# Reciprocal of the softmax sums in place: a matmul and four vector pieces instead of two trips through DRAM

## The chip, the core and the metric

The kernel runs on one core of a Trainium2 chip. The metric is the device time of one launch in microseconds (us). Engines are named as the profile names them: PE (matrix), DVE (vector), ACT (scalar), POOL (GpSimd) and SP, which here only issues DMAs.

## The reference

Sixteen images of 64 channels and 64 x 64 pixels pass through two layers.

```
x   = leaky(conv3x3(leaky(conv3x3(x))))            # convolutions
x1  = mamba(x)                                     # state-space scan along the 4096 pixels
q,k = w_q x1, w_k x1 ;  v = w_v x1                 # 32, 32 and 64 channels
out_s = softmax(q^T k) v                           # attention over 4096 pixels
out_c = softmax(xc xc^T) x1 ,  xc = w_cam x1       # attention over 64 channels
out = x1 + w_bn [out_c ; out_s]
```

The change touches one step of `softmax(q^T k) v`: the weighted sums of v have to be divided, pixel by pixel, by the sum of the exponentials.

## The kernel before

After the convolutions (some 840 us) everything runs in one pipeline whose unit is a **tick** `T`. There are 128 ticks to an image. In a tick, one group of the scan of an image, one step of the spatial attention of the image before, and one step of a search for row maxima (needed before the exponentials) stand beside each other. All engines run through the ticks in order, and each engine's work in a tick has a fixed order written in the code. A value passes from engine to engine by a semaphore. No engine can be far ahead: PE writes into a ring `RB` of four PSUM banks, and each use of a bank waits until the use four places earlier has been read by ACT or DVE (`take_bank`).

In a tick with everything in it, DVE does `dbu` (L1110, a product of two tiles in SBUF, into PSUM), the scan (L1120), what the tick's number asks for, and `max` (L1062, with a read of its accumulator). ACT does two exponentials (L972), `dA` (L978), `carry` (L983) and `gains` (L920), which `max` needs. PE does four score matmuls (L854, L856), the products with v (L865), two search matmuls (L805: `dif` for ACT, `max` for DVE), and in turn the sums (L879) or the reduction of states (L890). POOL multiplies the scan's result (L1227).

Attention goes by **quarters** of an image, 1024 queries in 32 ticks. Queries lie in two halves of 512, the first in partitions 0 to 63 of the accumulator `ACC`, the second in 64 to 127. The sums of the exponentials lie in a bank `DEN` in four blocks of 32 equal rows (even and odd steps, first and second half of the queries), since the matmul with a matrix of ones writes 32 rows. `ended(T - n)` is true `n` ticks behind the end of a quarter; that tick is called tick n here. At a quarter's end:

- tick 0: DVE copies `ACC` into `accs` (L1191); tick 1: ACT copies `DEN` into `dens` (L991).
- ticks 2 and 3: SP stores one row of each block to DRAM (L753) and loads the 4 x 512 values back, spread over 128 partitions (`dq`, L758).
- tick 5: DVE adds even and odd (L1196) and takes the reciprocal (L1197), of 128 x 8 values.
- ticks 6 and 7: SP stores them (L763) and loads them back, each half repeated over 64 partitions, into `rinv` (L769).
- tick 10: DVE multiplies `accs` by `rinv` (L1201); tick 13: DVE adds the channel attention and x1 (L1086); tick 14: SP stores the output.

There are 64 quarters. The first ends in tick 192; the scan's last tick is 2047, so 58 quarters have all of ticks 0 to 10 beside the scan, and six end after it.

Of the kernel before, what the change touches and what calls it, by code (L numbers as in the profile page):

```python
# [23 lines left out]
P = 128  # L24
# [10 lines left out]
CHUNK = 512  # L35
# [4 lines left out]
BLOCK = 32  # L40
# [26 lines left out]
C_END = C_SUM + GPB * BLOCK  # L67
SPREAD = CHUNK // P
# [30 lines left out]
class Span:  # L99
# [85 lines left out]
    def small_uses(self, T):  # L185
# [12 lines left out]
        done = self.ended(T - 13)  # L198
        if done:
            ev.append(("res", done))  # L200
# [30 lines left out]
def build(nc, x, w1, b1, w2, b2, w_in, cw, cb, w_dt_t, w_dt, dt_b, w_bc, a_log, skip, w_out,  # L231
# [5 lines left out]
    den_d = nc.dram_tensor("den_d", [4, CHUNK], F32, kind="Internal").ap()  # L237
    rin_d = nc.dram_tensor("rin_d", [2, CHUNK], F32, kind="Internal").ap()
# [4 lines left out]
    with ExitStack() as top:  # L243
        banks = [top.enter_context(nc.psum_tensor(f"bank{i}", [P, 512], F32)) for i in range(8)]
        convolutions(nc, banks, x, w1, b1, w2, b2, seq_d)
        pipeline(nc, banks, seq_d, (x1_d, parts_d, kx_d, vt_d, spread_d, bc_d, den_d, rin_d), w_in, cw, cb, w_dt_t,
# [143 lines left out]
def pipeline(nc, banks, seq_d, scratch, w_in, cw, cb, w_dt_t, w_dt, dt_b, w_bc, a_log, skip,  # L390
             w_out, w_out_t, w_cam_t, w_qk_t, w_v, w_bn1_t, w_bn2_t, consts, out):
    x1_d, parts_d, kx_d, vt_d, spread_d, bc_d, den_d, rin_d = scratch
    RB, (DBU, ACC, DEN, YPS) = banks[0:RING], banks[RING:]
    AUX = RB[0]
    with ExitStack() as ctx:
# [64 lines left out]
        dq = sb("dq", [P, 4, SPREAD])  # L460
        rq = sb("rq", [P, 2, SPREAD])
        rinv = sb("rinv", [P, CHUNK])
# [17 lines left out]
        with nc.Block() as block:  # L480
# [32 lines left out]
            def _(act):  # L513
# [17 lines left out]
                   cmax cexp catt_in nm3_in nm_row acc_in den_in st_den ld_den rec_in st_rin ld_rin st_out dstep""".split()  # L531
        S = {n: sem(n) for n in names}

        def span(j, images, tail, i):
# [37 lines left out]
            for T in range(sched.first, sched.last):  # L572
# [31 lines left out]
                for n, offset in (("max_in", TURN - 2), ("nm3_in", TURN), ("nm_row", TURN + 1), ("acc_in", MAIN + KT),  # L604
                                  ("den_in", MAIN + KT + 1),
                                  ("st_den", MAIN + KT + 2), ("ld_den", MAIN + KT + 3), ("rec_in", MAIN + KT + 5),
                                  ("st_rin", MAIN + KT + 6), ("ld_rin", MAIN + KT + 7), ("st_out", MAIN + KT + END), ("ld_x", MAIN + 15)):
# [17 lines left out]
            with nc.Block() as block:  # L625
                @block.sync
                def _(sp):
# [28 lines left out]
                    for T in range(first, last):  # L656
# [92 lines left out]
                        quarter = sched.ended(T - 2)  # L749
                        if quarter:  # L750
# [3 lines left out]
                        quarter = sched.ended(T - 3)  # L754
                        if quarter:
                            wait(sp, "st_den", quarter, 16)
                            wait(sp, "rec_in", sched.before(quarter))
                            issued(sp.dma_start(dq[:], den_d.rearrange("r (p j) -> p r j", j=SPREAD)), "ld_den")  # L758
                        quarter = sched.ended(T - 6)
                        if quarter:  # L760
                            wait(sp, "rec_in", quarter)
                            wait(sp, "ld_rin", sched.before(quarter), 32)
                            issued(sp.dma_start(rin_d.rearrange("h (p j) -> p h j", j=SPREAD), rq[:]), "st_rin")  # L763
                        quarter = sched.ended(T - 7)
                        if quarter:
                            wait(sp, "st_rin", quarter, 16)
                            wait(sp, "st_out", sched.before(quarter), 32)
                            for h in range(2):
                                issued(sp.dma_start(rinv[CH * h:CH * (h + 1), :],  # L769
                                                    rin_d[h].partition_broadcast(CH)), "ld_rin")  # L770
# [517 lines left out]
```

## Time and profile before

| | before |
|---|---|
| device time, median of 3 runs (lowest, highest) | 9215.23 us (9213.91, 9217.29) |
| the profiled execution's own time | 9213.91 us |
| its span, first to last instruction | 9212.1 us |
| PE busy | 8300.6 us (90%) |
| DVE busy | 7227.8 us (78%) |
| ACT busy | 6259.7 us (68%) |
| POOL busy | 3220.5 us (35%) |

The span lies 1.8 us below the execution's own time. Busy shares are averages over the convolutions, the 2048 ticks with the scan and the last ticks without it. A group of instructions is named by engine, line and tiles (output<-inputs).

### The profile page before, as it was taken

Reading aid. Unit: us, or ns where it says so; the run is one execution under the profiler, and the core shown is the slowest. Engines: PE = TensorE matmul, PEld = TensorE weight load, DVE = VectorE, ACT = ScalarE, POOL = GpSimd, SP = SyncE. Lnnn points to the kernel's source line nnn. Section 1 sums busy time; section 2 is a strip of 40 time slices with the busy share of each in tenths; the row PEclk is TensorE's granted clock in tenths of the full one; section 3 lists DMA queues with packets and bytes.
Section 4 is the critical chain, followed back from the end, with each engine's and each line's share of the span. In section 5 each row is a group of like instructions: output and inputs, shape, how many; then the busy total and the mean of one; then the engine's idle time right before and its main releaser. Section 6 shows DMA issues by size and latency. Waiting matters only on the chain. (4 is left out here: it accounts for less than half of the span.)

```text
span 9212.1 us, 136561 instructions
## 1 busy us (share of the span) xinstructions
PE 8300.6 (90%) x39494; PEld 2179.4 (24%) x39494; DVE 7227.8 (78%) x10984; ACT 6259.7 (68%) x12381; POOL 3220.5 (35%) x2315
## 2 busy tenths in 40 slices
PE   7885259999999999999999999999999999999999
PEld 2221012222222222222222222222222222222222
DVE  1114898988888888888898888888898888888821
ACT  1112457777777777777777777777777777777754
POOL 0002443433443434333343344343343434433300
PEclk9997669999999999999999999999999999999999
DMA  5545886777777777767777777777777777777610
GB/s 88 87 81 125 210 203 178 190 179 179 181 182 187 184 184 182 190 174 183 180 185 181 186 180 182 188 182 177 181 185 180 190 179 187 181 177 182 154 30 10
DMA packets 867860, 1529.57 MB, mean 166 GB/s; under 512 B 403304, under 2 KB 436784, under 8 KB 867120
## 3 DMA queue, kind: packets, MB, share of 16 engines
q1 hardware_dynamic: 864048, 1520.67, 68.0%
q8 instruction: 298, 4.88, 0.2%
q14 instruction: 442, 3.62, 0.2%
q10 hardware_dynamic: 3072, 0.40, 0.0%
HBM read 1326.60 MB, written 176.95 MB: 163 GB/s over the span
## 5 line engine op out<-in xcount | busy, mean ns | idle before, releaser
L1227 POOL TENSOR_TENSOR hst<-hst,cbc 128x512 f32<-128x512 f32 x2048 | 2839.3, 1387 | 4640.2 <-ACT carry L983 4019.7
L972 ACT ACTIVATE pr<-bank 128x512 f32<-128x512 f32 x4096 | 2224.0, 597 | 1049.8 <-PE bank L856 944.5
L1120 DVE TENSOR_TENSOR_SCAN hst<-dA,carry,bank 128x512 f32<-128x512 f32 x1792 | 2293.9, 1280 | 64.0
L865 PE MATMUL bank<-pr,vt 128*64 128x512 f32 x8192 | 2212.0, 618 | 0.0
L1062 DVE CUSTOM_DVE_ANT_0 gains<-bank,gains 128x512 f32<-128x512 f32 x2048 | 1405.7, 686 | 855.1 <-ACT gains L920 830.5
L1110 DVE TENSOR_TENSOR bank<-lanes,bbc 128x512 f32<-128x512 f32 x2048 | 1679.6, 820 | 76.8 <-DMA lanes<-spread_d 33.1
L854 PE MATMUL bank<-s1q,s1k 128*128 128x512 bf16 x4096 | 1572.6, 384 | 178.7 <-ACT pr L972 139.4
L978 ACT ACTIVATE dA<-lanes,small 128x512 f32<-128x512 f32 x2048 | 1489.5, 727 | 240.7 <-DMA lanes<-spread_d 149.4
L805 PE MATMUL bank<-s1kx,s1q 128*128 128x512 bf16 x4096 | 1338.8, 389 | 284.8 <-DVE mxp L1062 246.0
L856 PE MATMUL bank<-t2q,t2k 128*128 128x512 bf16 x4096 | 1554.4, 379 | 0.0
L920 ACT ACTIVATE gains<-bank 128x512 f32<-128x512 f32 x2048 | 1234.3, 603 | 188.7 <-PE bank L805 182.4
L879 PE MATMUL bank<-pr,ones 128*32 128x512 f32 x8192 | 1091.0, 605 | 0.0
L805 PEld LDWEIGHTS bank<-s1kx,s1q 128*128 128x128 bf16 x4096 | 275.3, 97 | 2108.8 <-issue 1120.1
L854 PEld LDWEIGHTS bank<-s1q,s1k 128*128 128x128 bf16 x4096 | 396.9, 97 | 1558.4 <-issue 876.6
L890 PE MATMUL bank<-hst,cst 128*32 128x512 f32 x4096 | 570.4, 630 | 89.0 <-POOL hst L1227 89.0
L865 PEld LDWEIGHTS bank<-pr,vt 128*64 128x64 f32 x8192 | 405.2, 135 | 870.1 <-issue 869.4
L362 ACT ACTIVATE biased<-bank,bias 128x512 f32<-128x512 f32 x128 | 87.9, 687 | 639.5 <-PE bank L349 639.5
L856 PEld LDWEIGHTS bank<-t2q,t2k 128*128 128x128 bf16 x4096 | 402.2, 98 | 323.4 <-issue 100.2
L349 PE MATMUL bank<-xpad,w1tap 128*64 128x512 f32 x1536 | 348.4, 617 | 110.5 <-DMA xpad<-in_x 110.5
L1136 DVE SCALAR_TENSOR_TENSOR cacc<-xin,small,cacc 128x512 f32<-128x512 f32 x384 | 343.9, 895 | 92.1 <-ACT cacc L1004 91.7
L983 ACT COPY carry<-hst 128x1 f32<-128x1 f32 x1792 | 343.3, 192 | 0.0
L373 DVE SCALAR_TENSOR_TENSOR ypad<-biased 64x512 f32<-64x512 f32 x64 | 43.8, 685 | 375.7 <-ACT biased L362 375.7
(108 smaller groups left out, 6030.5 us busy)
## 6 DMA issues: line engine op xcount, KB each, us to landing
lanes<-spread_d SPq DMA_DIRECT2D x2048, 512.0 KB, 5.3
seqt<-seq_d SPq DMA_DIRECT2D x256, 128.0 KB, 4.5
spread_d<-dsp SPq DMA_DIRECT2D x128, 256.0 KB, 2.0
spread_d<-usp SPq DMA_DIRECT2D x128, 256.0 KB, 2.0
bbc<-bc_d SPq DMA_DIRECT2D x128, 256.0 KB, 3.3
cbc<-bc_d SPq DMA_DIRECT2D x128, 256.0 KB, 3.9
xpad<-in_x SPq DMA_DIRECT2D x64, 256.0 KB, 6.4
ypad<-ypad SPq DMA_DIRECT2D x128, 128.0 KB, 2.8
```

Source lines behind the costliest of these rows:

```text
L805: mm = nc.tensor.matmul(bank[:].rearrange("p (c n) -> p c n", n=HALF), s1q[:, q, nt * P:(nt + 1) * P], keys[:, 2 * mc:2 * (mc + 1), 1 if k ...
L854: nc.tensor.matmul(bank[:], s1k[:, t * P:(t + 1) * P], s1q[:, q, cols], start=True, stop=False)
L856: nc.tensor.matmul(bank[:], t2k[:, t * P:(t + 1) * P], t2q[:, q, cols], start=False, stop=True).then_inc(S["ring_full"], 1)
L865: mm = nc.tensor.matmul(ACC[CH * h:CH * (h + 1), :], vt[:, t, :], pr[:, T % PRING, h, :], start=t == 0, stop=t == KT - 1)
L879: mm = nc.tensor.matmul(DEN[o:o + 32, :], ones[:], pr[:, (2 * p + par) % PRING, h, :], start=t == 1, stop=t == KT - 1, tile_position=(0, o))
L920: nc.scalar.activation(gains[:, k % 2, :], bank_of(e)[:], ACT.Relu).then_inc(S["act_took"], 1)
L972: nc.scalar.activation(pr[:, T % PRING, h, :], bank_of(("S", T, h))[:], ACT.Exp).then_inc(S["p_full"], 1)
L978: nc.scalar.activation(dA[:, (T + 1) % 2, :], lanes[:, (T + 1) % SLOTS, 0, :], ACT.Exp, scale=amat[:, g:g + 1]).then_inc(S["da_in"], 1)
L1062: nc.vector.tensor_tensor_reduce(out=gains[:, k % 2, :], in0=bank[:], in1=gains[:, k % 2, :], scale=1.0, scalar=LOWEST, op0=ALU.add, op1=A ...
L1110: nc.vector.tensor_tensor(DBU[:], lanes[:, T % SLOTS, 1, :], bbc[:, sl % 2, :], ALU.mult).then_inc(S["dbu_in"], 1)
L1120: nc.vector.tensor_tensor_scan(hst[:, T % HRING, :], dA[:, T % 2, :], DBU[:], carry[:, g:g + 1] if sl % CHUNKS else 0.0, ALU.mult, ALU.add ...
L1227: nc.gpsimd.tensor_tensor(h, h, cbc[:, (T - 1) // GROUPS % 2, :], ALU.mult).then_inc(S["hc_in"], 1)
```

## The change

The two trips through DRAM go, with their four tiles and five semaphores. In their place:

- a constant matrix, 128 columns more in `cst`: column `col` has a one in row 0 and row 64 (first half of the columns) or in row 32 and row 96 (second half);
- tick 3: PE multiplies it with `dens` (a new use "den" of the ring, 128 x 512 in float32). It adds even and odd and repeats each half over 64 partitions. ACT copies the bank back into `dens`;
- ticks 4, 5, 8 and 10: DVE takes the reciprocal of 128 columns of `dens` in place, on all 128 partitions. `rinv` is now another name for `dens`.

```diff
-C_END = C_SUM + GPB * BLOCK
-SPREAD = CHUNK // P
+C_DEN = C_SUM + GPB * BLOCK
+C_END = C_DEN + P
...
+    for col in range(P):
+        half = col // CH
+        c[32 * half, C_DEN + col] = 1
+        c[64 + 32 * half, C_DEN + col] = 1
...
-        done = self.ended(T - 13)
-        if done:
-            ev.append(("res", done))
+        for lag, name in ((3, "den"), (13, "res")):
+            done = self.ended(T - lag)
+            if done:
+                ev.append((name, done))
...
-        dq = sb("dq", [P, 4, SPREAD])
-        rq = sb("rq", [P, 2, SPREAD])
-        rinv = sb("rinv", [P, CHUNK])
+        rinv = dens
...
-                            wait(sp, "den_in", quarter)
-                            wait(sp, "ld_den", sched.before(quarter), 16)
-                            issued(sp.dma_start(den_d, dens[0:P:32, :]), "st_den")
...
-                            issued(sp.dma_start(dq[:], den_d.rearrange("r (p j) -> p r j", j=SPREAD)), "ld_den")
...
-                            issued(sp.dma_start(rin_d.rearrange("h (p j) -> p h j", j=SPREAD), rq[:]), "st_rin")
...
-                                issued(sp.dma_start(rinv[CH * h:CH * (h + 1), :],
-                                                    rin_d[h].partition_broadcast(CH)), "ld_rin")
...
+                        elif kind == "den":
+                            wait(pe, "den_in", c)
+                            mm = nc.tensor.matmul(bank[:], cst[:, C_DEN:C_DEN + P], dens[:], start=True, stop=True)
...
+                        elif kind == "den":
+                            dst, src = dens[:], bank[:]
...
-                            wait(act, "st_den", sched.before(done), 16)
+                            taken(act, ("res", sched.before(done)))
                             wait(act, "den", ((T - 1) // 2 - 1,))
                             nc.scalar.copy(dens[:], DEN[:]).then_inc(S["den_in"], 1)
...
-                        done = sched.ended(T - 5)
-                        if done:
-                            wait(dve, "ld_den", done, 16)
-                            wait(dve, "st_rin", sched.before(done), 16)
-                            link(nc.vector.tensor_tensor(rq[:], dq[:, 0:2, :], dq[:, 2:4, :], ALU.add))
-                            nc.vector.reciprocal(rq[:], rq[:]).then_inc(S["rec_in"], 1)
-                        done = sched.ended(T - 10)
-                        if done:
-                            wait(dve, "ld_rin", done, 32)
-                            link(nc.vector.tensor_tensor(accs[:], accs[:], rinv[:], ALU.mult))
+                        for part, lag in enumerate((4, 5, 8, 10)):
+                            done = sched.ended(T - lag)
+                            if done:
+
+                                cols = slice(part * P, (part + 1) * P)
+                                taken(dve, ("den", done))
+                                link(nc.vector.reciprocal(rinv[:, cols], dens[:, cols]))
+                                if part == 3:
+                                    link(nc.vector.tensor_tensor(accs[:], accs[:], rinv[:], ALU.mult))
```

`link` makes DVE wait until its own instruction has ended. Where the rows stand in each engine's order: first DVE in ticks 4 and 5, before (L1102 is `ysb`, L1110 `dbu`, L1120 the scan, L1146 the gate `u`, the two L1062 rows one `max`).

```order
L1102 SCALAR_TENSOR_TENSOR ysb<-u,small,bank 128x512
L1110 TENSOR_TENSOR bank<-lanes,bbc 128x512
L1120 SCALAR_TENSOR_TENSOR hst<-dA,carry,bank 128x512
L1062 ISA gains,mxp<-bank,gains 128x512
L1062 ISA mxp 128x1
L1110 TENSOR_TENSOR bank<-lanes,bbc 128x512
L1120 SCALAR_TENSOR_TENSOR hst<-dA,carry,bank 128x512
L1146 SCALAR_TENSOR_TENSOR u<-u,cacc 128x512
L1196 TENSOR_TENSOR rq<-dq 128x8
L1197 RECIPROCAL rq<-rq 128x8
L1062 ISA gains,mxp<-bank,gains 128x512
L1062 ISA mxp 128x1
```

The same place in the changed kernel, whose line numbers are its own:

```order
L1084 SCALAR_TENSOR_TENSOR ysb<-u,small,bank 128x512
L1092 TENSOR_TENSOR bank<-lanes,bbc 128x512
L1102 SCALAR_TENSOR_TENSOR hst<-dA,carry,bank 128x512
L1180 RECIPROCAL dens<-dens 128x128
L1044 ISA gains,mxp<-bank,gains 128x512
L1044 ISA mxp 128x1
L1092 TENSOR_TENSOR bank<-lanes,bbc 128x512
L1102 SCALAR_TENSOR_TENSOR hst<-dA,carry,bank 128x512
L1128 SCALAR_TENSOR_TENSOR u<-u,cacc 128x512
L1180 RECIPROCAL dens<-dens 128x128
L1044 ISA gains,mxp<-bank,gains 128x512
L1044 ISA mxp 128x1
```

A reciprocal of 128 x 128 stands ahead of `max` in tick 4 and in tick 5, where the two small instructions stood. Next DVE in tick 10, before:

```order
L1110 TENSOR_TENSOR bank<-lanes,bbc 128x512
L1120 SCALAR_TENSOR_TENSOR hst<-dA,carry,bank 128x512
L1179 TENSOR_TENSOR rest<-x1c,head 64x768
L1201 TENSOR_TENSOR accs<-accs,rinv 128x512
L1062 ISA gains,mxp<-bank,gains 128x512
L1062 ISA mxp 128x1
```

And in the changed kernel:

```order
L1092 TENSOR_TENSOR bank<-lanes,bbc 128x512
L1102 SCALAR_TENSOR_TENSOR hst<-dA,carry,bank 128x512
L1161 TENSOR_TENSOR rest<-x1c,head 64x768
L1180 RECIPROCAL dens<-dens 128x128
L1182 TENSOR_TENSOR accs<-accs,dens 128x512
L1044 ISA gains,mxp<-bank,gains 128x512
L1044 ISA mxp 128x1
```

The last reciprocal stands between `rest` and the product. In tick 8 one stands in the same way behind the difference L1174 and ahead of `max`. Last, PE in tick 3 and at the start of tick 4, before (L865 the products with v, L805 the search, L890 the reduction, L854 and L856 the scores):

```order
L865 MATMUL bank<-pr,vt 64x512 x2
L805 MATMUL bank<-s1kx,s1q 128x512 x2
L890 MATMUL bank<-hst,cst 32x512 x4
L854 MATMUL bank<-s1q,s1k 128x512
L856 MATMUL bank<-t2q,t2k 128x512
```

And in the changed kernel:

```order
L845 MATMUL bank<-pr,vt 64x512 x2
L782 MATMUL bank<-s1kx,s1q 128x512 x2
L870 MATMUL bank<-hst,cst 32x512 x4
L795 MATMUL bank<-dens,cst 128x512
L834 MATMUL bank<-s1q,s1k 128x512
L836 MATMUL bank<-t2q,t2k 128x512
```

One float32 matmul stands ahead of the scores of tick 4, and takes a place of its own in the ring.

## Rows read from the trace of the kernel before

**Rows 1.** The page: busy us of each engine (share of the span) xinstructions.

```profile
PE 8300.6 (90%) x39494; PEld 2179.4 (24%) x39494; DVE 7227.8 (78%) x10984; ACT 6259.7 (68%) x12381; POOL 3220.5 (35%) x2315
```

**Rows 2.** Busy time by stretch (start:end, length, engines, clock, DMA): the overlapped quarters.

```profile
1480.00:8650.00 7170.00, 6767.15 (x32610) 1739.42 (x32606) 6325.31 (x9658) 5498.05 (x10973) 2861.95 (x2065) 1.00 0.73 182
```

**Rows 3.** The chain that ended last (start us, us, what), from 8257 on.

```profile
8257.61 1.06 PE bank L828 x2
...
8381.12 0.09 DVE rq L1196
...
8382.11 0.39 PE bank L805
```

**Rows 4.** Groups by line and shape: count, busy us, mean ns, idle before.

```profile
L1201 DVE TENSOR_TENSOR accs<-accs,rinv 128x512 f32<-128x512 f32 x64 | 100.0, 1563 | 12.2 <-DMA rinv<-rin_d 10.4
...
L991 ACT COPY dens<-bank 128x512 f32<-128x512 f32 x64 | 38.8, 606 | 2.2 <-PE bank L879 2.2
...
L1197 DVE RECIPROCAL rq<-rq 128x8 f32<-128x8 f32 x64 | 13.0, 203 | 2.2
...
L1196 DVE TENSOR_TENSOR rq<-dq 128x8 f32<-128x8 f32 x64 | 9.9, 155 | 10.5 <-DMA dq<-den_d 10.5
...
L1211 DVE RECIPROCAL cst<-cst 64x1 f32<-64x1 f32 x16 | 2.5, 155 | 40.0 <-ACT catt L1038 40.0
```

**Rows 5.** Timeline (start us, us, instruction, idle before), ticks 4 to 6 of a quarter.

```profile
3987.70 1.08 ACT L972 ACTIVATE pr<-bank 128x512 f32<-128x512 f32 x2 [1.63 <-PE bank L856]
...
3989.35 0.70 DVE L1110 TENSOR_TENSOR bank<-lanes,bbc 128x512 f32<-128x512 f32 x1
3989.44 0.60 ACT L920 ACTIVATE gains<-bank 128x512 f32<-128x512 f32 x1
...
3990.09 1.28 DVE L1120 TENSOR_TENSOR_SCAN hst<-dA,carry,bank 128x512 f32<-128x512 f32 x1
...
3991.14 1.28 POOL L1234 TENSOR_TENSOR ysb<-ysb,zs 128x512 f32<-128x512 f32 x1
...
3991.28 0.67 DVE L1062 CUSTOM_DVE_ANT_0 gains<-bank,gains 128x512 f32<-128x512 f32 x1
...
3991.87 1.10 DVE L1110 TENSOR_TENSOR bank<-lanes,bbc 128x512 f32<-128x512 f32 x1
...
3994.20 0.74 DVE L1146 SCALAR_TENSOR_TENSOR u<-u,cacc 128x512 f32<-128x512 f32 x1
...
3994.87 0.15 DVE L1196 TENSOR_TENSOR rq<-dq 128x8 f32<-128x8 f32 x1
...
3995.18 0.69 DVE L1062 CUSTOM_DVE_ANT_0 gains<-bank,gains 128x512 f32<-128x512 f32 x1
...
3995.79 0.70 DVE L1110 TENSOR_TENSOR bank<-lanes,bbc 128x512 f32<-128x512 f32 x1
...
3995.93 0.39 PE L805 MATMUL bank<-s1kx,s1q 128*128 128x512 bf16 x1 [0.67 <-DVE mxp L1062]
```

**Rows 6.** Timeline, DVE in tick 21 of that quarter and the start of 22.

```profile
4053.69 1.09 DVE L1110 TENSOR_TENSOR bank<-lanes,bbc 128x512 f32<-128x512 f32 x1
...
4056.70 0.68 DVE L1062 CUSTOM_DVE_ANT_0 gains<-bank,gains 128x512 f32<-128x512 f32 x1
...
4057.32 0.69 DVE L1110 TENSOR_TENSOR bank<-lanes,bbc 128x512 f32<-128x512 f32 x1
```

**Rows 7.** Timeline, ticks 8 to 11 of that quarter.

```profile
4006.94 0.69 DVE L1062 CUSTOM_DVE_ANT_0 gains<-bank,gains 128x512 f32<-128x512 f32 x1
...
4011.40 0.69 DVE L1062 CUSTOM_DVE_ANT_0 gains<-bank,gains 128x512 f32<-128x512 f32 x1 [0.52 <-ACT gains L920]
...
4014.19 1.98 POOL L1227 TENSOR_TENSOR hst<-hst,cbc 128x512 f32<-128x512 f32 x1 [0.33 <-DVE hst L1120]
...
4015.06 1.66 DVE L1201 TENSOR_TENSOR accs<-accs,rinv 128x512 f32<-128x512 f32 x1
...
4017.37 1.40 DVE L1110 TENSOR_TENSOR bank<-lanes,bbc 128x512 f32<-128x512 f32 x1
...
4017.51 0.61 PE L805 MATMUL bank<-s1kx,s1q 128*128 128x512 bf16 x2 [1.15 <-DVE mxp L1062]
```

**Rows 8.** Timeline, the end of the last quarter.

```profile
9191.18 0.58 ACT L991 COPY dens<-bank 128x512 f32<-128x512 f32 x1 [2.25 <-PE bank L879]
...
9200.96 0.69 DVE L1201 TENSOR_TENSOR accs<-accs,rinv 128x512 f32<-128x512 f32 x1 [5.23 <-DMA rinv<-rin_d]
```

More of the change, by code:

```diff
@@ L236, in build @@
     kx_d = nc.dram_tensor("kx_d", [IMAGES, 2, QDIM, L], BF16, kind="Internal").ap()
-    den_d = nc.dram_tensor("den_d", [4, CHUNK], F32, kind="Internal").ap()
-    rin_d = nc.dram_tensor("rin_d", [2, CHUNK], F32, kind="Internal").ap()
     bc_d = nc.dram_tensor("bc_d", [2, 2 * D_STATE, CHUNK], F32, kind="Internal").ap()
@@ L245, in build @@
         convolutions(nc, banks, x, w1, b1, w2, b2, seq_d)
-        pipeline(nc, banks, seq_d, (x1_d, parts_d, kx_d, vt_d, spread_d, bc_d, den_d, rin_d), w_in, cw, cb, w_dt_t,
+        pipeline(nc, banks, seq_d, (x1_d, parts_d, kx_d, vt_d, spread_d, bc_d), w_in, cw, cb, w_dt_t,
                  w_dt, dt_b, w_bc, a_log, skip, w_out, w_out_t, w_cam_t, w_qk_t, w_v, w_bn1_t,
@@ L391, in pipeline @@
              w_out, w_out_t, w_cam_t, w_qk_t, w_v, w_bn1_t, w_bn2_t, consts, out):
-    x1_d, parts_d, kx_d, vt_d, spread_d, bc_d, den_d, rin_d = scratch
+    x1_d, parts_d, kx_d, vt_d, spread_d, bc_d = scratch
     RB, (DBU, ACC, DEN, YPS) = banks[0:RING], banks[RING:]
@@ L530, in pipeline @@
                    pv den ld_kx0 ld_kx1 ld_kx2 ld_kx3 ld_k0 ld_k1 ld_k2 ld_k3 ld_q0 ld_q1 ld_q2 ld_q3 ld_x max_in
-                   cmax cexp catt_in nm3_in nm_row acc_in den_in st_den ld_den rec_in st_rin ld_rin st_out dstep""".split()
+                   cmax cexp catt_in nm3_in nm_row acc_in den_in st_out dstep""".split()
         S = {n: sem(n) for n in names}
@@ L604, in span @@
                 for n, offset in (("max_in", TURN - 2), ("nm3_in", TURN), ("nm_row", TURN + 1), ("acc_in", MAIN + KT),
-                                  ("den_in", MAIN + KT + 1),
-                                  ("st_den", MAIN + KT + 2), ("ld_den", MAIN + KT + 3), ("rec_in", MAIN + KT + 5),
-                                  ("st_rin", MAIN + KT + 6), ("ld_rin", MAIN + KT + 7), ("st_out", MAIN + KT + END), ("ld_x", MAIN + 15)):
+                                  ("den_in", MAIN + KT + 1), ("st_out", MAIN + KT + END), ("ld_x", MAIN + 15)):
                     quarter = sched.quarter_at(T, offset)
@@ L748, in _ @@
                                                     image_of(x1_d, a)[:, o:o + CHUNK]), "ld_x")
-                        quarter = sched.ended(T - 2)
-                        if quarter:
-                            wait(sp, "den_in", quarter)
-                            wait(sp, "ld_den", sched.before(quarter), 16)
-                            issued(sp.dma_start(den_d, dens[0:P:32, :]), "st_den")
[L754 to L757, printed above, removed]
-                            issued(sp.dma_start(dq[:], den_d.rearrange("r (p j) -> p r j", j=SPREAD)), "ld_den")
[L759 to L762, printed above, removed]
-                            issued(sp.dma_start(rin_d.rearrange("h (p j) -> p h j", j=SPREAD), rq[:]), "st_rin")
[L764 to L768, printed above, removed]
-                                issued(sp.dma_start(rinv[CH * h:CH * (h + 1), :],
-                                                    rin_d[h].partition_broadcast(CH)), "ld_rin")
                         quarter = sched.ended(T - END)
@@ L946, in small_use @@
                         bank = bank_of(e)
-                        h = c % 4 if kind == "z" else c % 2
+                        h = 0 if kind == "den" else c % 4 if kind == "z" else c % 2
                         if kind == "xin":
```

## The prediction, as it stood before the changed kernel had run

> **What bounds the kernel now.** The page's first part comes first: PE is busy 90% of the span, DVE 78% [rows 1]. That points to PE, and to room on DVE; but it averages over stages. The busy time of the stretch with quarters ended beside the scan gives DVE 6325.3 of 7170 us, 88%, at PE's full clock [rows 2]. DVE's 12% of idle time is some 15 us in the 124 us of a quarter (the count is 32 ticks: 7170 us over 58 quarters is 123.6 us). The question is then in which ticks that idle time lies, and the chain and the timeline tell it. Followed back from the end, the chain changes engine inside a quarter. In ticks 2 to 5 it stays on DVE and passes through the small addition L1196; from there `max` of tick 5 releases a search matmul, and the chain goes on on PE [rows 3]. The timeline of another quarter shows the same: from the scan of tick 4 to `dbu` of tick 6 DVE has no idle time in front of any instruction, and PE's L805 of tick 6 has waited 0.67 us for `max` [rows 5]. Behind tick 5 PE and ACT lead, DVE waits for ACT 0.52 us before `max` of tick 9; in tick 10 DVE leads again, and PE waits 1.15 us for its `max` [rows 7].
>
> There is a built-in trial of what DVE's time is worth there. Tick 21 is tick 5 without L1196 and L1197. From `dbu` to the next `dbu` tick 5 takes 3995.79 - 3991.87 = 3.92 us [rows 5], tick 21 takes 4057.32 - 4053.69 = 3.63 us [rows 6]. The difference, 0.29 us, is the cost of the two: L1196 starts 0.31 us ahead of `max` [rows 5]. Nothing of it was hidden.
>
> **The price of a reciprocal of 128 columns.** No row shows one. Two rows show small ones: 155 ns for one column, 203 ns for 8; an addition of 8 columns takes 155 ns [rows 4]. The slope is 48 / 7 = 6.9 ns a column, and the addition, 48 ns cheaper with 8 columns, says the same. With it, 128 columns take 155 + 127 x 6.9 = 1.03 us, and with the wait for its own end (L1196 of 0.15 us is followed 0.19 us later) 1.07 us. The bounds: if the 48 ns were another fixed cost, 128 columns at the pace of `max` (512 in 0.69 us) would take 0.2 + 0.17 = 0.37 us; at the other end 1.25 us, if the slope between so few columns is a fifth too low. I take 1.07, as two rows agree on the slope. The Trainium skill has a rule here ("VectorE: DVE Perf Modes", First, the fixed hardware budget): the reciprocal divides iteratively with a repeat count of 8. At its 0.96 GHz that is 8.3 ns a column and an estimate of 1.2 us for 128, against the 6.9 ns of the rows; by it the sum below would be some 40 us higher.
>
> **The change part by part**, for a quarter that ends beside the scan.
>
> *Tick 3, PE and ACT.* The float32 matmul of 128 x 512 costs what L828's costs on the chain: 1.06 us for its two passes [rows 3]. The scores of tick 4 stand behind it, so the exponentials, `dA`, `carry` and `gains` of tick 4 come 1.06 us later. ACT's copy of the bank (0.61 us, as L991 [rows 4]) falls into the 1.63 us in which ACT waits for those scores [rows 5]. Is the 1.06 us covered? `gains` of tick 4 ends at 3990.04 and `max` takes it at 3991.28 [rows 5]: 1.24 us of cover, and 1.07 more from the reciprocal ahead of it. PE itself meets its 0.67 us of waiting in tick 6, which the reciprocals lengthen by 1.8. So it costs nothing; without the reciprocals' delay it would cost 1.06 - 0.67 = 0.4 us. The ring gets one use more, so `dif` of tick 4 waits for `max` of tick 3, which by then is read.
>
> *Tick 4.* The reciprocal stands between scan and `max`, where DVE is never idle: +1.07 us. Against it, `dbu` of tick 5 takes 1.10 us instead of 0.69 because POOL's L1234 runs beside it until 3992.42; 1.07 us later it would be clear of that, but may meet POOL's next product. I take 0 for this, with 0.4 either way.
>
> *Tick 5.* +1.07, and the two small instructions go: -0.31. Net +0.76 us. What waits behind is `max`, and for it PE's L805 and all of tick 6. Both delays reach PE in full, 1.83 us.
>
> *Tick 8.* +1.07 us ahead of `max`. In tick 9 DVE has 0.52 us of idle time [rows 7], which takes up that much: +0.55 us, on DVE's side of tick 10.
>
> *Tick 10.* +1.07 us between `rest` and the product, and PE waits for `max` behind them. Here something comes back. The product takes 1.66 us at 4015.06, beside POOL's L1227 of 1.98 us [rows 7]; with POOL still, in the last quarter, 0.69 us [rows 8]. `dbu` of tick 11 shows the same with 1.40 us [rows 7]. The new reciprocal has one input and would run in part of POOL's time, and what follows would meet less of it. Two such meetings are worth 0.97 + 0.71 us at most, and a shift of everything by 0.5 us can make new ones with POOL's next products. I take -0.5 us, between 0 and -1. The Trainium skill's rule is ("GPSIMD Engine Reference", 1. Specifications) that POOL contends with DVE's instructions of two SBUF inputs or of a two-port mode. The product agrees with it, 1.66 against 0.69 us; whether the reciprocal counts among the others no run here shows yet.
>
> *Sum:* 1.07 + 0.76 + 0.55 + 1.07 - 0.5 = 2.95 us, times 58 = 171 us. The 4 transfers that go were off this path: DVE's product waited for `rinv` 10.4 us in all 64 quarters [rows 4], of which 5.23 us are the last one's [rows 8], so in nearly all of them SP's part was done in time.
>
> *The six quarters without the scan.* DVE has nothing to do there, PE leads: the matmul costs 1.06 us in five of them, +5 us. In the last, the chain from the end of `dens` (9191.76) to the product's start (9200.96) was 9.2 us [rows 8]. It becomes 1.06 for the matmul, 0.6 for ACT's copy, 4 x 1.07 for the reciprocals and about 0.3 for three handovers, 6.2 us: -3 us.
>
> *Total:* 171 + 5 - 3 = 173 us on the profiled execution's own 9213.91 us, which is 9387 us; the median of the runs is 1.3 us above that execution, so **9388 us**.
>
> **The range.** Low, per quarter, with 1.0 us for a reciprocal: tick 4 0.6, tick 5 0.7, ticks 8 and 10 together 0.5 with the whole relief, sum 1.8 us, 104 us in all, 9321. High: reciprocals of 1.25 us add 0.72, and no relief from POOL 0.5: 4.2 us, 242 us in all, 9460. I narrow this to 9450, since both at once are unlikely, and widen the low end to 9300, as an idle stretch may take up more than the one in tick 9.
>
> **The rivals.**
>
> *A. PE is the bound, DVE's room takes the reciprocals.* For it: 90% against 78% [rows 1], and 15 us of idle time in a quarter for 4 us of work. Then the matmul costs 1.06 us in each of 64 quarters and the tail gives 3 back: +65 us, 9280. Against it: ticks 5 and 21, where 0.3 us of DVE's time cost 0.3 us [rows 5, 6].
>
> *B. The reciprocal is short.* At 0.37 + 0.04 us each: tick 4 +0.4, tick 5 +0.1, tick 8 covered, tick 10 +0.4, less 0.5 to 1 from POOL. The net is between +0.4 and -0.1 us; I take 0.1, +6 us in 58 quarters, +5 for the five matmuls, and -6 in the last quarter, where 3 us of reciprocals fall away against the forecast. That is no change, 9220. Against it stand the two small reciprocals.
>
> *C. Faster: POOL's share of the port decides.* If the reciprocals are short and push DVE's two-input instructions out of POOL's products, the product gives 0.97 us, `dbu` of tick 11 0.71, `dbu` of tick 5 0.41, against 0.9 us of short reciprocals on the path: -1.2 us a quarter, -70 us, 9145. The place is ticks 5, 10 and 11. It decides from where a reciprocal costs less than some 0.8 us, since three of them stand on the path, less 0.31 for what goes. For it speaks the 1.66 us product; against it the slope again, and that PE's wait of 0.67 us leaves room for no more than what DVE gains there.
>
> **Chances.** The forecast 0.80, A 0.08, B 0.07, C 0.05. A measurement of this kernel can tell about 0.2% (18 us) from no change. Forecast and A are slower: 0.88; B 0.07 the same; C 0.05 faster. The range leaves out A, B and C.
>
> **What would show it.** The reciprocal's group: 256 instructions of some 1.03 us; under 0.6 the forecast falls. `dbu` to `dbu` of tick 4 goes from 2.52 us (3989.35 to 3991.87) to about 3.6, of tick 5 from 3.92 to about 4.7. PE's wait for `max` in tick 6 grows from 0.67 to 1.4 us. The product of tick 10 is well under 1.66 us in most quarters, or the relief was not there. No idle time of DVE stands before a reciprocal of the overlapped quarters. If a quarter grows by 1 us only, A was right; if by 4, the relief was missing and the idle time of tick 9 moved too.

## The result, and the profile after

The changed kernel takes 9445.57 us (median of 6 runs, 9440.51 to 9454.93); the kernel before took 9214.59 us beside it (6 runs, 9213.59 to 9217.29). The ratio is 1.0251, with a 95% interval of 1.0239 to 1.0265: slower, by 231 us. The forecast was 9388 us and 173 us more; the time lies inside the range, close to its upper end.

The page of the changed kernel, busy us of each engine, answers to [rows 1]:

```profile
PE 8334.9 (88%) x38977; PEld 2213.4 (23%) x39622; DVE 7490.6 (79%) x11112; ACT 6298.8 (67%) x12445; POOL 3166.4 (34%) x2315
```

DVE is busy 263 us longer, and the kernel takes 231 us more.

The groups by line and shape of the changed kernel (count | busy us, mean ns | idle before), which answer to [rows 4]:

```profile
L1180 DVE RECIPROCAL dens<-dens 128x128 f32<-128x128 f32 x256 | 241.7, 944 | 16.8 <-ACT dens L945 12.9
...
L1182 DVE TENSOR_TENSOR accs<-accs,dens 128x512 f32<-128x512 f32 x64 | 44.3, 692 | 2.2
```

A reciprocal of 128 columns takes 944 ns in the mean. Nearly all of the idle time ahead of them (12.9 of 16.8 us) lies in the quarters without the scan. The product, 1563 ns in the mean before [rows 4], is down to 692 ns: 55.7 us less in all. L1196 and L1197, 22.9 us [rows 4], are gone. Of DVE's 263 us, 163 us are the reciprocals less the product's gain and these two. The other 100 us are longer times of instructions that the change did not touch.

Where in a quarter the time lies shows from `dbu` to `dbu`, as the prediction measured it. The means over the 57 quarters whose 32 ticks all lie beside the scan, worked out from the starts of `dbu` in both timelines:

| ticks | before, us | after, us | difference | forecast |
|---|---|---|---|---|
| 4 | 2.50 | 3.49 | +0.99 | +1.07 |
| 5 to 7 | 11.57 | 12.18 | +0.61 | +0.76 |
| 8, 9 | 8.62 | 9.85 | +1.23 | +0.55 |
| 10, 11 | 8.56 | 8.84 | +0.28 | +0.57 |
| 12, 13 | 7.38 | 8.17 | +0.80 | 0 |
| whole quarter | 125.08 | 129.04 | +3.97 | +2.95 |

3.97 us in 58 quarters are 230 of the 231 us. From the start of the scan's last tick to the end it is 491.1 us before and 491.7 after. (All other ticks together differ by under 0.1 us.)

The timeline of the changed kernel (start us, us, engine, line, instruction, idle before), some rows of DVE, POOL and PE in ticks 4 to 11 of one quarter:

```profile
4068.52 0.93 DVE L1180 RECIPROCAL dens<-dens 128x128 f32<-128x128 f32 x1
4069.04 1.27 POOL L1215 TENSOR_TENSOR ysb<-ysb,zs 128x512 f32<-128x512 f32 x1
...
4072.10 1.04 DVE L1128 SCALAR_TENSOR_TENSOR u<-u,cacc 128x512 f32<-128x512 f32 x1
...
4074.65 1.23 DVE L1092 TENSOR_TENSOR bank<-lanes,bbc 128x512 f32<-128x512 f32 x1
...
4074.79 0.39 PE L782 MATMUL bank<-s1kx,s1q 128*128 128x512 bf16 x1 [1.34 <-DVE mxp L1044]
...
4085.80 0.95 DVE L1180 RECIPROCAL dens<-dens 128x128 f32<-128x128 f32 x1
...
4089.75 1.38 POOL L1208 TENSOR_TENSOR hst<-hst,cbc 128x512 f32<-128x512 f32 x1 [4.26 <-ACT carry L965]
4090.03 1.64 DVE L1150 SCALAR_TENSOR_TENSOR dsp<-dtx,em 128x512 f32<-128x512 f32 x1
...
4091.60 0.68 DVE L1044 CUSTOM_DVE_ANT_0 gains<-bank,gains 128x512 f32<-128x512 f32 x1
...
4092.21 1.38 DVE L1092 TENSOR_TENSOR bank<-lanes,bbc 128x512 f32<-128x512 f32 x1
...
4092.34 0.39 PE L782 MATMUL bank<-s1kx,s1q 128*128 128x512 bf16 x1 [1.43 <-DVE mxp L1044]
...
4096.91 0.69 DVE L1182 TENSOR_TENSOR accs<-accs,dens 128x512 f32<-128x512 f32 x1
4097.14 1.59 POOL L1208 TENSOR_TENSOR hst<-hst,cbc 128x512 f32<-128x512 f32 x1 [2.43 <-ACT carry L965]
...
4098.25 1.03 DVE L1092 TENSOR_TENSOR bank<-lanes,bbc 128x512 f32<-128x512 f32 x1
...
4098.39 0.61 PE L782 MATMUL bank<-s1kx,s1q 128*128 128x512 bf16 x2 [1.85 <-DVE mxp L1044]
```

Three things are to be seen. PE's wait for `max` in tick 6 is 1.34 us where it was 0.67 [rows 5], in tick 11 1.85 where it was 1.15 [rows 7]. Before `max` of tick 9 (4091.60) DVE no longer has the 0.52 us of idle time of [rows 7]: the reciprocal of tick 8 and a longer `dsp` took it. And POOL meets other instructions: the product is clear of it, but `dsp` of tick 9 takes 1.64 us and `dbu` of tick 10 takes 1.38.

### The profile page after: what moved, and what is told of

It reads as the page before. It is cut to its first block and busy times, and to the rows that moved or that the text cites. A ratio compares the mean times of both kernels' runs of the same rounds, so it can differ in the third digit from the quotient of the medians.

```text
span 9443.9 us, 135784 instructions
## 1 busy us (share of the span) xinstructions
PE 8334.9 (88%) x38977; PEld 2213.4 (23%) x39622; DVE 7490.6 (79%) x11112; ACT 6298.8 (67%) x12445; POOL 3166.4 (34%) x2315
## 5 line engine op out<-in xcount | busy, mean ns | idle before, releaser
L1208 POOL TENSOR_TENSOR hst<-hst,cbc 128x512 f32<-128x512 f32 x2048 | 2807.6, 1371 | 4892.0 <-ACT carry L965 4289.1
L1102 DVE TENSOR_TENSOR_SCAN hst<-dA,carry,bank 128x512 f32<-128x512 f32 x1792 | 2294.0, 1280 | 64.0
L1092 DVE TENSOR_TENSOR bank<-lanes,bbc 128x512 f32<-128x512 f32 x2048 | 1707.5, 834 | 79.9 <-DMA lanes<-spread_d 35.2
L834 PE MATMUL bank<-s1q,s1k 128*128 128x512 bf16 x3451 | 1330.8, 386 | 138.7 <-ACT pr L954 96.9
```

Source lines behind the costliest of these rows:

```text
L834: nc.tensor.matmul(bank[:], s1k[:, t * P:(t + 1) * P], s1q[:, q, cols], start=True, stop=False)
L1092: nc.vector.tensor_tensor(DBU[:], lanes[:, T % SLOTS, 1, :], bbc[:, sl % 2, :], ALU.mult).then_inc(S["dbu_in"], 1)
L1102: nc.vector.tensor_tensor_scan(hst[:, T % HRING, :], dA[:, T % 2, :], DBU[:], carry[:, g:g + 1] if sl % CHUNKS else 0.0, ALU.mult, ALU.add ...
L1208: nc.gpsimd.tensor_tensor(h, h, cbc[:, (T - 1) // GROUPS % 2, :], ALU.mult).then_inc(S["hc_in"], 1)
```

## The experiments

The times are medians, each with its ratio to the kernel before, run on the same chip beside it (9216.13, 9214.56 and 9216.16 us in the three sets). "Low clock" below means a stretch of some 3.4 us in which PE's granted clock is 0.5, that is 1.2 of 2.4 GHz. Every kernel has a longer one, of 6.8 us or more, in tick 31 of four quarters, each behind a wait of PE of over 7 us; apart from these the kernel before has none in the overlapped quarters.

**Reciprocals of one column** in place of 128. All other parts of the change stay; the division is left out but for four columns.

```diff
-                                cols = slice(part * P, (part + 1) * P)
+                                cols = slice(part * P, part * P + 1)
```

> The changed kernel, but each of the four reciprocals takes one column instead of 128 (the other columns stay sums, so the output is not the reference's). PE's matmul, ACT's copy, the ring's extra use and the missing DRAM trips all stay. If the reciprocals' length is the cost: per overlapped quarter about +0.2 in tick 4, -0.1 in tick 5, +0.2 in tick 10, less what the product no longer loses to POOL: between -1 and +0.4 us, so 9155 to 9240 us. If PE's float32 matmul, ACT's copy or the ring's use is the cost (rival A and its kin): 64 x 1.06 us or more stays, 9280 to 9440 us.

Measured: 9260.96 us, ratio 1.0051 (1.0034 to 1.0067), +0.88 us a quarter: tick 4 +0.20, tick 5 +0.61, tick 8 +0.14, tick 9 -0.14, and 2.6 us less behind the scan. The time lies between the two that were expected. So the length of the reciprocals costs 185 of the 231 us, and rival A, by which PE's matmul was to cost 65 us, falls: it costs no tick the 1.06 us that it takes. But 0.61 us in tick 5 is more than two reciprocals of one column there and in tick 4 can cost, with L1196 and L1197 gone. The timeline of this kernel, DVE and POOL in ticks 4 and 5:

```profile
4003.20 0.69 DVE L1092 TENSOR_TENSOR bank<-lanes,bbc 128x512 f32<-128x512 f32 x1
...
4005.13 0.14 DVE L1180 RECIPROCAL dens<-dens 128x1 f32<-128x1 f32 x1
...
4005.65 1.28 POOL L1215 TENSOR_TENSOR ysb<-ysb,zs 128x512 f32<-128x512 f32 x1
...
4005.92 1.57 DVE L1092 TENSOR_TENSOR bank<-lanes,bbc 128x512 f32<-128x512 f32 x1
...
4008.72 1.03 DVE L1128 SCALAR_TENSOR_TENSOR u<-u,cacc 128x512 f32<-128x512 f32 x1
```

POOL's `ysb` starts 0.27 us ahead of `dbu` and runs beside it for 1.01 us; before, it started 0.73 us ahead of `dbu` and ended 0.55 us behind its start [rows 5]. `dbu` takes 1.57 us instead of 1.10, `u` 1.03 instead of 0.74. Counted from `dbu` of tick 4, `ysb` starts 2.45 us later here (4005.65 - 4003.20) and 1.79 before (3991.14 - 3989.35). The one thing of the change left in this kernel that can make POOL late is PE's matmul ahead of the scores of tick 4, behind which ACT's `carry` stands, on which POOL waits; DVE was moved by no more than 0.20 us. ACT's copy is not the reason: the kernel with the small reciprocal, further down, has four small matmuls there and no copy, and `ysb` starts 2.34 us behind `dbu` in the mean, against 2.46 here and 1.78 before. (The matmul's place in the ring is not told apart from the matmul itself.) That is the matmul's price, and it is paid on DVE: 0.47 + 0.29 us, less the 0.3 for L1196 and L1197, plus 0.15 for the small reciprocal, comes to 0.6.

**The kernel before, with the four reciprocals** (of a spare tile), in the same places. DRAM trips and L1196, L1197 stay, and there is no matmul.

```diff
+                        for part, lag in enumerate((4, 5, 8, 10)):
+                            if sched.ended(T - lag):
+                                cols = slice(part * P, (part + 1) * P)
+                                link(nc.vector.reciprocal(spare[:, cols], spare[:, cols]))
```

> The kernel before with all its DRAM trips, and four reciprocals of 128 x 128 of a spare tile in ticks 4, 5, 8 and 10 on top. If the reciprocals are the cost: the changed kernel's 4.0 us a quarter, and 0.3 more since the small ones stay: 9215 + 58 x 4.3 = 9464, 9430 to 9500 us. If the way through PE and ACT is the cost: under 9300 us.

Measured: 9504.4 us, ratio 1.0309 (1.0292 to 1.0327), +5.00 us a quarter: more than the whole change, and a little above the time expected. Ticks 4 and 5 have +0.99 and +1.18, as DVE's path would have it, but tick 7 has +1.35, and there stands no reciprocal. The timeline of this kernel, PE in ticks 4, 6 and 7:

```profile
4088.45 1.06 PE L881 MATMUL bank<-pr,ones 128*32 128x512 f32 x8
...
4097.06 0.39 PE L807 MATMUL bank<-s1kx,s1q 128*128 128x512 bf16 x1 [2.52 <-DVE mxp L1064]
...
4097.38 1.86 PE L881 MATMUL bank<-pr,ones 128*32 128x512 f32 x8
...
4099.17 1.99 PE L830 MATMUL bank<-u,wdt 128*128 128x512 f32 x2
```

Eight matmuls of 32 rows take 1.86 us behind the wait and 1.06 in tick 4; the two of L830 take 1.99, where the same pair takes 1.12 in the changed kernel. The granted clock is 0.5. It is so in 51 of 58 quarters, each time behind this wait of 2.5 us. Ticks 6 and 7 together take 9.07 us with it and 7.71 without, so of this kernel's 288 us some 70 are the low clock. So a wait for DVE can cost PE a second time, behind it. That was in none of my theories, and the next question was whether it is in the changed kernel too.

**The halves.** First 128 columns in ticks 4 and 5 and one in 8 and 10, then the other way round.

```diff
-                                cols = slice(part * P, (part + 1) * P)
+                                cols = slice(part * P, (part + 1) * P if part < 2 else part * P + 1)
```

> The changed kernel with full reciprocals in ticks 4 and 5 and one column in ticks 8 and 10 (so the output is not the reference's). The traces put 1.6 us a quarter on ticks 4 to 7: 9215 + 93 = 9308 us if the delay travels alone; if it also moves DVE's products against POOL's in ticks 9 to 12, up to 1 us a quarter more or less, 9250 to 9370.

> The changed kernel with one column in ticks 4 and 5 and full reciprocals in ticks 8 and 10 (so the output is not the reference's). The traces put 2.4 us a quarter on ticks 8 to 13, of which 1.9 less 0.5 of idle time is the reciprocals themselves and the rest new meetings with POOL and low clock: 9215 + 139 = 9354 us if all of that comes with these two; 9215 + 85 = 9300 us if the meetings need the delay of ticks 4 and 5 too.

Measured: the first two alone 9306.85 us, ratio 1.0099 (1.0082 to 1.0116), +1.65 us a quarter; the last two alone 9388.89, ratio 1.0188 (1.0171 to 1.0205), +2.99 us, with low clock in 10 quarters. The first is as expected, the second is 35 us above the higher of its two times. Over the kernel with one column everywhere that is 46 us for the first pair and 128 us for the last. Together, 9260.96 + 46 + 128 = 9435 us, 11 us under the changed kernel: the pairs hardly touch each other. The last pair is the dear one, although the forecast gave it 1.12 us a quarter against 1.83 for the first.

**The low clock in the changed kernel.** It is there in 17 of 58 quarters, in tick 11, and never at that place in the kernel before. The busy time of PE by stretch (start:end, length, PE, PEld, DVE, ACT, POOL, granted clock, DMA share, GB/s), first a quarter without and then one with it:

```profile
4098.00:4105.00 7.00, 6.55 (x38) 2.33 (x40) 6.87 (x10) 4.10 (x8) 2.00 (x2) 1.00 0.92 236
6693.00:6698.00 5.00, 4.78 (x18) 1.00 (x18) 4.90 (x7) 3.42 (x6) 0.25 (x2) 0.66 0.91 238
```

And the timeline of the changed kernel in the second:

```profile
6692.71 0.60 PE L782 MATMUL bank<-s1kx,s1q 128*128 128x512 bf16 x2 [1.84 <-DVE mxp L1044]
...
6694.30 0.61 PE L834 MATMUL bank<-s1q,s1k 128*128 128x512 bf16 x1
...
6696.12 1.76 PE L845 MATMUL bank<-pr,vt 128*64 128x512 f32 x4
...
6699.04 0.69 DVE L1044 CUSTOM_DVE_ANT_0 gains<-bank,gains 128x512 f32<-128x512 f32 x1 [0.88 <-ACT gains L900]
```

The four products with v take 1.76 us, where they take 1.08 at the full clock, and DVE then waits 0.88 us before `max` of tick 12. Ticks 11 to 13 take 12.18 us in these quarters and 10.59 in the others. Two experiments put work into PE's waits. The first repeats the search matmul `dif` five times, which came to lie ahead of the wait of tick 10:

```diff
+                            for _ in range(6 if kind == "dif" and k == 16 else 1):
```

> The changed kernel with the search matmul `dif` of tick 10 issued six times into the same bank instead of once (same result): 5 x 0.22 = 1.1 us of PE's work inside the 1.43 us in which PE waits for `max` in tick 10. If the low granted clock in tick 11 of 17 quarters comes of PE's waits and costs 1.42 us each time, it is gone and the time is 24 us lower, about 9421 us. If the low clock costs nothing or has another cause: 9445 us; if the extra matmuls stand in the way, up to 64 us more.

Measured: 9451.19 us, ratio 1.0256 (1.0242 to 1.027), no gain, and low clock in 14 quarters still. The timeline of this kernel says why:

```profile
4088.29 1.47 PE L783 MATMUL bank<-s1kx,s1q 128*128 128x512 bf16 x6
...
4090.11 0.39 PE L783 MATMUL bank<-s1kx,s1q 128*128 128x512 bf16 x1 [0.34 <-DVE mxp L1045]
...
4096.16 0.60 PE L783 MATMUL bank<-s1kx,s1q 128*128 128x512 bf16 x2 [1.85 <-DVE mxp L1045]
```

The wait of tick 10 shrank from 1.43 to 0.34 us; the one of tick 11, behind which the clock falls, stayed. The second repeats the second pair of score matmuls of tick 11 three times more, which lies ahead of that wait:

```diff
+                        for _ in range(4 if h and sched.ended(T - 11) else 1):
```

> The changed kernel with the second pair of score matmuls of tick 11 issued four times instead of once (same result): 3 x 0.43 = 1.3 us of PE's work ahead of its 1.85 us wait for `max` of tick 10. If the low granted clock comes of that wait, no quarter has it any more; the gain of 24 us is set against what the later exponential moves, so 9400 to 9460 us. If the wait is not its cause, the low clock stays in 10 to 20 quarters.

Measured: 9424.36 us, ratio 1.0227 (1.021 to 1.0244): 21 us less than the changed kernel, although PE does more. Low clock in no quarter. Its timeline:

```profile
4487.33 0.60 PE L782 MATMUL bank<-s1kx,s1q 128*128 128x512 bf16 x2 [0.55 <-DVE mxp L1046]
4487.87 1.07 PE L872 MATMUL bank<-hst,cst 128*32 128x512 f32 x8
```

The same wait is 0.55 us, and what follows runs at the full clock. Behind the scan the repeated matmuls cost 6 us, so in the overlapped quarters the gain is 27 us: 17 quarters x (12.18 - 10.59) = 27 us. So the low clock of the changed kernel needs PE's wait for `max` in tick 11 and costs 27 of the 231 us. The wait alone is not enough: it is 1.8 us long in 54 of the 58 quarters, of which 17 have the low clock, and the kernel before with four reciprocals has the same wait of 1.8 us at that place in 36 quarters, none of them with low clock behind it. One of them, at the full clock behind the wait:

```profile
4122.31 0.60 PE L807 MATMUL bank<-s1kx,s1q 128*128 128x512 bf16 x2 [1.85 <-DVE mxp L1064]
4122.85 1.07 PE L892 MATMUL bank<-hst,cst 128*32 128x512 f32 x8
```

**POOL's products cut to 8 columns in ticks 3 to 13**, in the changed kernel and in the one before. The scan's results and the gates are then only partly multiplied; DVE, PE and ACT do all of their work.

```diff
+                        W = 8 if any(sched.ended(T - n) for n in range(3, 14)) else CHUNK
...
-                            nc.gpsimd.tensor_tensor(h, h, cbc[:, (T - 1) // GROUPS % 2, :],
+                            nc.gpsimd.tensor_tensor(h[:, 0:W], h[:, 0:W], cbc[:, (T - 1) // GROUPS % 2, 0:W],
```

(and in the same way for `ysb` and `usp`)

> The changed kernel in which POOL's products in ticks 3 to 13 of each quarter cover 8 columns instead of 512 (work left out, the output is not the reference's), to be compared with b9, not with the kernel before. If DVE's instructions with two inputs in SBUF lose time where POOL's products run beside them, DVE's sit at their short times in both, and the reciprocals alone are left: per quarter 1.0 in tick 4, 0.7 in tick 5, 0.5 in ticks 8 and 9, 1.0 in tick 10, sum 3.2 us or less where new idle time takes some up: a9 - b9 between 120 and 190 us, against 230 with POOL's full products. If meetings with POOL don't matter: a9 - b9 = 230 us.

> The kernel before with POOL's products in ticks 3 to 13 of each quarter cut to 8 columns (work left out, the output is not the reference's). If the meetings cost time, those of dbu in tick 5, the difference in tick 8, the product in tick 10 and dbu in tick 11 go, 0.4 + 1.0 + 1.0 + 0.7 us of DVE's, of which about half lies on the path: 9215 - 58 x 1.5 = 9128, between 9080 and 9200 us. If they don't: 9215 us.

Measured: 9282.22 us with the change (ratio 1.0075, 1.0058 to 1.0092), 9128.53 without (0.9905, 0.9888 to 0.9922). Two results. The kernel before gains 88 us when POOL keeps out of DVE's way in a third of the ticks. And without POOL's wide products the change costs 154 us, not 231: +2.60 us a quarter, in tick 4 +0.99, 5 +0.65, 8 +0.98, 9 -0.98, 10 +0.99, and nothing elsewhere; no low clock. Tick 8 and 9 in the timeline of the short kernel with the change:

```profile
4420.71 0.95 DVE L1180 RECIPROCAL dens<-dens 128x128 f32<-128x128 f32 x1
...
4424.94 0.69 DVE L1150 SCALAR_TENSOR_TENSOR dsp<-dtx,em 128x512 f32<-128x512 f32 x1
...
4426.21 0.69 DVE L1044 CUSTOM_DVE_ANT_0 gains<-bank,gains 128x512 f32<-128x512 f32 x1 [0.57 <-ACT gains L900]
```

and of the short kernel without it:

```profile
4362.73 0.69 DVE L1168 SCALAR_TENSOR_TENSOR dsp<-dtx,em 128x512 f32<-128x512 f32 x1
...
4364.98 0.69 DVE L1062 CUSTOM_DVE_ANT_0 gains<-bank,gains 128x512 f32<-128x512 f32 x1 [1.56 <-ACT gains L920]
```

DVE waits 1.56 us before `max` of tick 9 without the reciprocal and 0.57 with it: the reciprocal of tick 8 is hidden altogether. In the real pair `dsp` takes 1.64 us in place of 0.69. The cover is smaller there too. These are L1174 of tick 8 in the kernel before and in the short one:

```profile
4005.46 1.45 DVE L1174 TENSOR_TENSOR x1c<-x1c 64x256 f32<-64x256 f32 x1
```

```profile
4359.03 0.42 DVE L1174 TENSOR_TENSOR x1c<-x1c 64x256 f32<-64x256 f32 x1
```

Beside POOL it takes 1 us more. By as much the idle time of the kernel before is smaller, 0.52 us [rows 7] against 1.56 in the short kernel.

**The reciprocals where DVE has idle time**: ticks 7, 15, 16 and 17, the product in tick 23, the last sum in tick 29, the output's store and the load of x behind it.

```diff
-                        for part, lag in enumerate((4, 5, 8, 10)):
+                        for part, lag in enumerate((7, 15, 16, 17)):
...
+                        if sched.ended(T - 23):
+                            link(nc.vector.tensor_tensor(accs[:], accs[:], rinv[:], ALU.mult))
```

> The changed kernel with the four reciprocals in ticks 7, 15, 16 and 17, the product in tick 23 and the sum with x1 in tick 29, ticks in which DVE of the kernel before has 0.9 to 2.2 us of idle time. If the place on DVE's path is the cost: -0.3 for the small instructions, -1.0 for the product that leaves tick 10, +0.6 for the matmul's shift of POOL against DVE in tick 5, up to +0.5 for the rest: 9155 to 9250 us. If DVE's added work counts wherever it stands: above 9400 us.

Measured: 9228.42 us, ratio 1.0014 (1.0005 to 1.0023): 217 us less than the changed kernel with the same instructions, and 14 us more than before. Tick 10 gives 1.67 us back, since the product is gone from it, and ticks 11 and 12 another 0.67; 0.34 in tick 5 (the matmul's shift of POOL again) and 0.4 to 0.6 in each of ticks 13, 14, 29 and 31 take it away. Low clock in 11 quarters, in ticks 17 and 18.

**A small reciprocal, of 128 x 8 from PSUM**, as before, but without DRAM: PE turns `dens` by four small matmuls against two columns of ones, and spreads the reciprocals by eight matmuls from a broadcast operand in tick 9; DVE multiplies straight from that bank.

```diff
+                            for j in range(4):
+                                mm = nc.tensor.matmul(bank[:, 2 * j:2 * j + 2], dens[:, j * P:(j + 1) * P],
+                                                      cst[:, C_DEN:C_DEN + 2], start=True, stop=True)
...
+                            nc.vector.reciprocal(rq[:], bank[:, 0:8]).then_inc(S["dve_took"], 1)
...
+                            nc.vector.tensor_tensor(accs[:], accs[:], bank[:], ALU.mult).then_inc(S["dve_took"], 1)
```

> No DRAM trip either, but the sums are transposed by four matmuls of two columns in tick 3, DVE takes one reciprocal of 128 x 8, and eight matmuls with the identity spread it into a bank in tick 9, from which DVE multiplies (output as the reference's). The product has one input in PSUM and does not meet POOL: -1.0 us a quarter in tick 10, the reciprocal 0.1 less, PE's extra matmuls 0.5 in tick 3 and 1.2 in tick 9 into waits of 0.7 and 0.9 us: 9155 to 9260 us. If what counts is any extra work on PE, +1.7 us a quarter, 9310 us.

Measured: 9233.42 us, ratio 1.0021 (1.0012 to 1.003). 212 us of the change's loss are gone with the wide reciprocals and the product's new place and input; what stays is 0.31 us a quarter and 4 us behind the scan. The product with one input in PSUM takes 682 ns in the mean of all 64 quarters, beside POOL or not.

**The kernel before with its product later**: tick 17 in place of 10, the last sum in tick 23, and the store and the load of x behind it.

```diff
-                        done = sched.ended(T - 10)
+                        done = sched.ended(T - 17)
```

> The kernel before with its DRAM trips, and only the product moved from tick 10 to tick 17 and the sum with x1 from tick 13 to tick 23, where DVE has idle time. If the place decides: the product's 1.66 us leave tick 10, of which PE's wait of 1.15 us can be won: -1.0 us a quarter, 9150 to 9180 us. If the product in tick 10 was hidden: 9215 us.

Measured: 9188.08 us, ratio 0.9971 (0.9961 to 0.9981). This beats both kernels, the one before by 26 us, and is 8 us above the time expected. Ticks 10 to 12 give 2.34 us a quarter back; ticks 13 and 14 take 0.91 of it away and tick 25 takes 1.01. It has low clock in 9 quarters, in ticks 17 and 18. One trial on the latter, with the store and the load of x three ticks later still:

```diff
-END = 24
+END = 27
```

> The kernel before with the product in tick 17, the sum with x1 in tick 23 as in the run before, but the output's store in tick 27 and the load of x1 in tick 28 instead of 24 and 25, so that SP does not stand waiting for tick 23 with the next loads of `lanes` behind it. If that wait made tick 25 1.0 us longer: 9188 - 58 = 9130, 9120 to 9160 us. If tick 25 has another cause: 9188 us.

Measured: 9191.63 us, ratio 0.9974 (0.9964 to 0.9984), and tick 25 has its +1.01 us as before. The store and the load are not its cause, which stays open.

## Why the prediction was right in direction, and short in size

- **What bounds a quarter: right.** DVE's order in ticks 4, 5 and 10 sets PE's time there. With POOL short, each of these three reciprocals costs a tick its own length (0.99, 0.65 with 0.3 for what goes, 0.99), the one of tick 8 is hidden, and nothing else changes. The busy shares of [rows 1] said the opposite; the comparison of ticks 5 and 21 [rows 5, 6] said it right.
- **The price of a reciprocal: a little too high.** 944 ns in the mean and some 0.98 with the wait for its end, against 1.03 and 1.07. The slope from 8 to 128 columns is (944 - 203) / 120 = 6.2 ns a column, not 6.9. Rival B's 0.41 us and rival C, which needed under 0.8, fall with it. The Trainium skill's repeat count of 8 ("VectorE: DVE Perf Modes", First, the fixed hardware budget), from which I had worked out 8.3 ns a column and an estimate of 1.2 us, is further off; here the measurement decides.
- **"Tick 3 costs nothing": wrong.** The matmul itself is covered as I argued. But it moves ACT's `carry` by 1.02 us and POOL's two products of tick 4 by 0.94 and 0.68 us against DVE, and tick 5 pays some 0.6 us for it where the reciprocals have one column. In the full change the reciprocals move DVE along: `dbu` of tick 5 takes 0.80 us in the mean against 1.11 before, but `dbu` of tick 6 takes 1.24 against 0.74, and `u` 1.05 against 0.77. The 0.50 us of tick 6 come back in tick 7, where DVE's wait for `gains` goes from 0.80 to 0.29 us in the mean. So ticks 4 to 7 cost 1.60 us against the forecast's 1.83, and the sum looks better than its terms. The wait of tick 7 in the two timelines, before and after:

```profile
4002.78 0.69 DVE L1062 CUSTOM_DVE_ANT_0 gains<-bank,gains 128x512 f32<-128x512 f32 x1 [0.81 <-ACT gains L920]
```

```profile
4081.64 0.69 DVE L1044 CUSTOM_DVE_ANT_0 gains<-bank,gains 128x512 f32<-128x512 f32 x1 [0.28 <-ACT gains L900]
```
- **Tick 8: the reciprocal's part right, the meeting missed.** The forecast was +0.55 us, the reciprocal less the idle time of [rows 7]. That idle time is 0.55 us in the mean of the kernel before and 0.04 in the changed one, so the reciprocal leaves some 0.47 us. Ticks 8 and 9 lose 1.23 us, more than its whole length, since `dsp` goes from 0.69 to 1.58 us in the mean. With POOL out of the way the reciprocal costs nothing, as L1174 too is 1 us shorter there and leaves more idle time.
- **Tick 10 and POOL's relief: the step that failed.** I had taken -0.5 us. The product's own part came in full, from 1.65 to 0.69 us in the mean of the overlapped quarters. But the term is a sum over all meetings, and I had looked at those that end. `dsp` +0.89, `dbu` of tick 10 +0.61 (0.72 to 1.33) and `low` in tick 12 +0.17 (1.03 to 1.20) stand against the product's -0.96 and `dbu` of tick 11's -0.37: +0.34 us in ticks 9 to 12 where -0.5 was taken. My sentence that a shift "can make new ones" was right and was put at nothing. The prediction had also written what a quarter longer by 4 us would mean, that the relief is missing and the idle time of tick 9 moved too; it is 3.97 us. The relief is missing; the idle time of tick 9 went as forecast.
- **The clock: not foreseen.** A longer wait of PE, 1.85 us, is followed by 3.4 us at half the clock in 17 of 58 quarters. 27 us.
- **The six quarters without the scan: about right.** +0.6 us where +2 was forecast. Timeline of the changed kernel, the last of them, against [rows 8]:

```profile
9426.90 0.58 ACT L973 COPY dens<-bank 128x512 f32<-128x512 f32 x1 [2.25 <-PE bank L859]
...
9429.38 3.92 DVE L1180 RECIPROCAL dens<-dens 128x128 f32<-128x128 f32 x4 [2.79 <-ACT dens L945]
9433.33 0.69 DVE L1182 TENSOR_TENSOR accs<-accs,dens 128x512 f32<-128x512 f32 x1
```

From the end of `dens` (9427.48) to the product it is 5.85 us, where the forecast had 6.2 and the kernel before 9.2.

The account of the 231 us, by the experiments: 154 us are the reciprocals on DVE's path and what else the change does without POOL (the two kernels with short products); 27 us are the low clock (the repeated scores); the remaining 50 us go to DVE's meetings with POOL, by difference and not by a run of their own. Short products also give the kernel before 1 us more idle time ahead of `max` of tick 9, so this parting is not the only one.

The means of the real pair part a quarter's 3.97 us in another way. The four reciprocals add 3.9 us and the small instructions take 0.35 away. Meetings with POOL add 0.8 us in all, the five just named and those of ticks 5 and 6. DVE's idle time in ticks 7 and 9 takes up 1.0 us, and 0.6 us of new idle time stands in ticks 12 and 13, nearly 0.5 of it from the low clock (27 us over 58 quarters). The forecast had 3.97 for the first two together, -0.5 for the meetings, 0.5 us taken up and no new idle time. Its reciprocals were 0.4 us too dear and its idle time 0.5 too small, which hid 0.9 of the 1.9 us a quarter that it missed in the meetings and behind the low clock. The range held, but in part by this cancelling.

## What to carry to other kernels

An instruction put into a tuned order does two things: it takes its own time where its engine leads, and it moves its engine against all others, so that the instructions that run beside each other, and slow each other, are other ones. The first can be read off a trace before the change; of the second only the meetings that end could be here, so they are no credit until those that begin are counted too. A quick trial is to cut the other engine's work to a few columns, in the kernel before and in the one after, and to see by how much the change's cost falls. It also moves idle time, so its answer is a size and not an exact share.

## What the runs showed of the hardware that I had not expected

The reciprocal takes 925 to 955 ns wherever it stands, beside POOL (4068.52 above, with `ysb` from 4069.04) or not. It has one input. The instructions of two SBUF inputs go from 0.69 to as much as 1.66 us beside POOL, `dsp` among them. This is the Trainium skill's rule ("GPSIMD Engine Reference", 1. Specifications): POOL contends with DVE's instructions of two SBUF inputs. The prediction had left open on which side the reciprocal stands; the trace agrees with the rule.

PE's clock fell behind a single wait of PE inside a busy quarter: behind waits of 2.5 us in 51 of 58 quarters, behind waits of 1.8 us at one place in 17 of 58 quarters and at the same place of another kernel in none of 36, and where the wait was 0.55 us in none. The granted clock was then 0.5 for some 3.4 us, in 3 of the 51 for 6.8. Why it is 17 and not all no run here settles; extra work ahead of the wait one tick earlier left it at 14.
